# One operation for both heads' level queries, 64-row level products, and exponents with a spare column

### What is the reference?

```python
def step(S, inp):
    rt, dt, kt, vt, at, bt = inp          # dt = exp(w)
    sa = jnp.einsum('bhij,bhj->bhi', S, at)
    S = S * dt[:, :, None, :] + sa[..., None] * bt[:, :, None, :] + vt[..., None] * kt[:, :, None, :]
    y = jnp.einsum('bhij,bhj->bhi', S, rt)
    return (S, y)
```

### What does the change do?

Three things change in the recurrence. The queries' product with the exponentials is one operation over 128 partitions per level, where it was one per head on 64; the tile has no place for the other head's zeros any more. The level products, and the products of r with the unscaled keys, are made per head on 64 rows with 32 columns, where both heads went through 128 rows with 64 columns; the two heads write to different banks, and ScalarE's copy of r by head goes. The exponents of a level are kept once per block with a spare column in front, and the a side and the r side read windows of it one column apart, where a shifted copy of them was made. The merge of all levels waits for one signal after all products. Every engine's list of positions is new.

```diff
-                nc.gpsimd.memset(b.r_t[:, :, :, :], 0.0)
...
-                nc.gpsimd.memset(b.q_lev[:, :, :, :, :, :], 0.0)
-                base = LEVELS * 3 * D
                 for level in range(LEVELS):
-                    begins = b.e_in[:, :, 3 * D * level:3 * D * level + D].rearrange("p r (n m) -> p r n m", m=1 << level)
+                    n, m, first = P // 2 >> level, 1 << level, level_begin(level)
+                    begins = b.e_in[:, :, first:first + n * (m + 1)].rearrange("p r (n m) -> p r n m", m=m + 1)
                     nc.gpsimd.memset(begins[:, :, :, 0:1], 0.0)
-                nc.gpsimd.memset(b.e_in[:, :, base:base + P].rearrange("p r (c s) -> p r c s", s=C)[:, :, :, 0:1], 0.0)
...
+def level_begin(level):
+
+    return sum((P // 2 >> n) * ((1 << n) + 1) + P // 2 for n in range(level))
+
+
+ENDS_AT = level_begin(LEVELS)
+STARTS_AT = ENDS_AT + P
+
+
+def windows(ap):
+
+    return bass.AP(tensor=ap.tensor, offset=ap.offset, ap=[list(ap.ap[0]), [1, 2], list(ap.ap[1]), [1, ap.shape[2] - 1]])
...
-        self.e_in = sb("b_e_in", [P, 2, LEVELS * 3 * D + 2 * P])
-        self.q_lev = sb("b_q_lev", [P, 2, LEVELS, HB, 2, D])
+        self.e_in = sb("b_e_in", [P, 2, STARTS_AT])
+        self.q_lev = sb("b_q_lev", [P, 2, LEVELS, 2, D])
...
-    A_K, R_K = lambda e: 2 * e, lambda e: 2 * e + 1
-    A_B, R_B = lambda e: 4 + 2 * e, lambda e: 4 + 2 * e + 1
+    A_K, R_K, A_B, R_B = lambda e: 4 * e, lambda e: 4 * e + 1, lambda e: 4 * e + 2, lambda e: 4 * e + 3
+    levels_bank = mem.bank12.rearrange("p (e q) -> p e q", e=HB)
...
         mid = left[:, :, m - 1:m].to_broadcast([P, n, m])
-        out = e_in[:, 192 * level:192 * (level + 1)].rearrange("p (q n m) -> p q n m", q=3, m=m)
-        if m > 1:
-            engine.tensor_tensor(out[:, 0, :, 1:m], right[:, :, 0:m - 1],
-                                 left[:, :, m - 1:m].to_broadcast([P, n, m - 1]), ALU.subtract)
-        engine.tensor_tensor(out[:, 1], right, mid, ALU.subtract)
-        engine.tensor_tensor(out[:, 2], mid, left, ALU.subtract)
+        lead = e_in[:, first:first + n * (m + 1)].rearrange("p (n m) -> p n m", m=m + 1)
+        back = e_in[:, first + n * (m + 1):first + n * (m + 1) + D].rearrange("p (n m) -> p n m", m=m)
+        engine.tensor_tensor(lead[:, :, 1:m + 1], right, mid, ALU.subtract)
+        engine.tensor_tensor(back, mid, left, ALU.subtract)
 
     def chunk_exponents(engine, i):
         cum, e_in = a.cum[:, token_slice(i)], a.e_in[:, i % 2]
-        engine.tensor_tensor(by_chunk(e_in[:, base + P:base + 2 * P]),
-                             by_chunk(cum)[:, :, C - 1:C].to_broadcast([P, NC, C]), by_chunk(cum), ALU.subtract)
-        engine.tensor_copy(by_chunk(e_in[:, base:base + P])[:, :, 1:C],
-                           by_chunk(cum)[:, :, 0:C - 1]).then_inc(sem["c_ein"], 1)
+        engine.tensor_tensor(by_chunk(e_in[:, ENDS_AT:ENDS_AT + P]),
+                             by_chunk(cum)[:, :, C - 1:C].to_broadcast([P, NC, C]), by_chunk(cum),
+                             ALU.subtract).then_inc(sem["c_ein"], 1)
...
+    def from_starts(i):
+
+        return a.e_out[:, i % 2, STARTS_AT:STARTS_AT + NC * (C + 1)].rearrange("p (c s) -> p c s", s=C + 1)
...
-            nc.scalar.activation(a.e_out[:, i % 2, 0:base // 2], a.e_in[:, i % 2, 0:base // 2], ACT.Exp)
-            nc.scalar.activation(a.e_out[:, i % 2, base // 2:base + 2 * P], a.e_in[:, i % 2, base // 2:base + 2 * P], ACT.Exp)
-            nc.scalar.activation(a.e_out[:, i % 2, base + 2 * P:base + 3 * P], a.cum[:, token_slice(i)],
+            for part in (slice(0, STARTS_AT // 2), slice(STARTS_AT // 2, STARTS_AT)):
+                nc.scalar.activation(a.e_out[:, i % 2, part], a.e_in[:, i % 2, part], ACT.Exp)
+            nc.scalar.activation(from_starts(i)[:, :, 1:C + 1], by_chunk(a.cum[:, token_slice(i)]),
                                  ACT.Exp).then_inc(sem["c_exps"], 1)
 
-        def r_by_head(i):
+        def block_diagonal(i):
+
             if not has_output(i):
                 return
-            if i >= 2:
-                wait("c_levels_done", at(i - 2))
-            for e in range(HB):
-                last = nc.scalar.copy(a.r_t[head(e), i % 2, e, :], a.ar[head(e), 1, token_slice(i)])
-            last.then_inc(sem["c_r_raw"], 1)
...
-        def level_factors(i, level):
-            return a.e_out[:, i % 2, 192 * level:192 * (level + 1)].rearrange("p (q n m) -> p q n m", q=3, m=1 << level)
+        def query_factors(i, level):
+
+            m, first = 1 << level, level_begin(level)
+            return windows(a.e_out[:, i % 2, first:first + D // m * (m + 1)].rearrange("p (n m) -> p n m", m=m + 1))
+
+        def key_factors(i, level):
+            first = level_begin(level + 1) - D
+            return a.e_out[:, i % 2, first:first + D].rearrange("p (n m) -> p n m", m=1 << level)
...
-                        level_factors(i, level)[:, 2:3].to_broadcast([P, 2, D >> level, 1 << level]), ALU.mult)
+                        key_factors(i, level).unsqueeze(1).to_broadcast([P, 2, D >> level, 1 << level]), ALU.mult)
                 last.then_inc(sem["c_lin"], 1)
             return inputs
 
-        def level_queries(h, *levels):
...
+        def level_queries(*levels):
             def inputs(i):
                 wait("c_exps", at(i))
                 if i >= 2:
@@ -2239,33 +2246,30 @@
                 kinds = 2 if has_output(i) else 1
                 for level in levels:
                     last = nc.vector.tensor_tensor(
-                        a.q_lev[head(h), i % 2, level, h, 0:kinds, :].rearrange("p x (n m) -> p x n m", m=1 << level),
-                        level_side(a.ar[head(h), 0:kinds, token_slice(i)], level, 1),
-                        level_factors(i, level)[head(h), 0:kinds], ALU.mult)
+                        a.q_lev[:, i % 2, level, 0:kinds, :].rearrange("p x (n m) -> p x n m", m=1 << level),
+                        level_side(a.ar[:, 0:kinds, token_slice(i)], level, 1),
+                        query_factors(i, level)[:, 0:kinds], ALU.mult)
...
-            last = nc.vector.tensor_tensor(a.from_start[:, i % 4, 0, :], a.ar[:, 0, token_slice(i)],
-                                           e_out[:, base:base + P], ALU.mult)
+            last = nc.vector.tensor_tensor(by_chunk(a.from_start[:, i % 4, 0, :]), by_chunk(a.ar[:, 0, token_slice(i)]),
+                                           from_starts(i)[:, :, 0:C], ALU.mult)
             if has_output(i):
-                last = nc.vector.tensor_tensor(a.from_start[:, i % 4, 1, :], a.ar[:, 1, token_slice(i)],
-                                               e_out[:, base + 2 * P:base + 3 * P], ALU.mult)
+                last = nc.vector.tensor_tensor(by_chunk(a.from_start[:, i % 4, 1, :]), by_chunk(a.ar[:, 1, token_slice(i)]),
+                                               from_starts(i)[:, :, 1:C + 1], ALU.mult)
...
-                if level < LEVELS - 1:
-                    wait("c_low_levels_done", at(i))
-                else:
-                    wait("c_levels_done", at(i))
+                q = slice(0, 4) if has_output(i) else slice(0, 4, 2)
+                kinds = 4 if has_output(i) else 2
+                wait("c_levels_done", at(i))
...
-        def level_product(level, i):
-            r = i % 2
-            kinds = 2 if has_output(i) else 1
-            for x in range(2):
-                for c in range(NC):
-                    q = a.q_lev[:, r, level, :, 0:kinds, c * C // 2:(c + 1) * C // 2]
-                    out = mem.bank12[chunk(c), P * level + D * x:P * level + D * (x + 1)] \
-                        .rearrange("p (e y m) -> p e y m", e=HB, y=2)[:, :, 0:kinds, :]
-                    last = nc.tensor.matmul(out, a.k_lev[:, r, level, x, chunk(c)], q, start=True, stop=True)
-            return last
-
-        def low_levels(i):
+        def levels(i):
+            r, kinds = i % 2, 2 if has_output(i) else 1
             wait("c_lin", INPUT_STEPS * at(i))
             layers_bank12()
             if i >= 1:
-                wait("c_acc_level", LEVELS * (i - 1) + LEVELS - 1)
-            for level in range(LEVELS - 1):
-                last = level_product(level, i)
-            last.then_inc(sem["c_low_levels_done"], 1)
-
-        def high_level(i):
-            r = i % 2
-            layers_bank12()
-            if i >= 1:
                 wait("c_acc", at(i - 1))
-            last = level_product(LEVELS - 1, i)
+            for level in range(LEVELS):
+                for x in range(2):
+                    first = D * level + C * x
+                    for c in range(NC):
+                        for e in range(HB):
+                            out = levels_bank[chunk(c), e, first:first + C].rearrange("p (y m) -> p y m", y=2)[:, 0:kinds, :]
+                            last = nc.tensor.matmul(out, a.k_lev[head(e), r, level, x, chunk(c)],
+                                                    a.q_lev[head(e), r, level, 0:kinds, c * C // 2:(c + 1) * C // 2],
```

(166 more changed lines are left out.)

128 lines of the change are left out of this document (31 added, 97 removed).

### What did one profiled run look like?

How to read it: one execution, slowest core, us unless ns; L and a number is a source line. 1 busy time by engine, 2 the same in 40 slices (tenths; PEclk the granted TensorE clock), 3 DMA queues, 4 the chain that set the end, 5 groups by cost and what they waited for, 6 DMA issues and landing times. The chain is left out here.

```text
span 580.1 us, 14571 instructions; the slowest of 8 cores (570.1 to 580.1 us)
## 1 busy us (share of the span) xinstructions
PE 470.3 (81%) x5648; PEld 337.0 (58%) x5648; DVE 409.5 (71%) x1091; ACT 302.5 (52%) x913; POOL 301.1 (52%) x414
## 2 busy tenths in 40 slices
PE   1836478999999899898999647798986789877895
PEld 1535135768776567686565235576564467544774
DVE  3453569786669988767753798997668975668754
ACT  0420028767673987842335344653432886166861
POOL 1801557847337669623424497743335584247830
PEclk9956568888888999999999776989879999987999
DMA  8930001100000110100000000000000200010000
GB/s 228 279 86 1 0 19 38 35 21 20 10 1 19 38 37 20 29 2 1 0 2 0 1 3 5 3 3 5 4 2 1 55 20 11 19 36 2 20 10 23
DMA packets 11124, 16.12 MB, mean 28 GB/s; under 512 B 2352, under 2 KB 6320, under 8 KB 10928
## 3 DMA queue, kind: packets, MB, share of 16 engines
q1 hardware_dynamic: 11056, 15.20, 9.9%
HBM read 8.57 MB, written 0.33 MB: 15 GB/s over the span
## 5 line engine op out<-in xcount | busy, mean ns | idle before, releaser
L884 ACT ACTIVATE probs<-logits,neg_max 128x128 f32<-128x128 f32 x208 | 80.9, 393 | 4.2 <-DVE neg_max L505 4.1
L1188 PE MATMUL bank<-wqkv,hT 128*128 128x512 f32 x104 | 62.1, 728 | 15.2 <-DVE rot_s L550 13.2
L335 POOL TENSOR_TENSOR rot_c<-rot_c,rot_s 128x1024 f32<-128x1024 f32 x26 | 61.4, 2361 | 10.9 <-DVE rot_s L550 10.8
L318 POOL TENSOR_TENSOR probs<-probs,sums 128x512 f32<-128x512 f32 x52 | 53.8, 1041 | 21.8 <-DVE sums L517 21.3
L837 ACT ACTIVATE sq<-bank 128x1024 f32<-128x1024 f32 x26 | 26.6, 1022 | 66.3 <-PE bank L1188 66.2
L341 POOL TENSOR_TENSOR rot_c<-rot_c,rnorm 128x1024 f32<-128x1024 f32 x26 | 49.5, 1902 | 11.9 <-ACT rnorm L863 10.1
L1299 PE MATMUL bank<-hnT,w 128*128 128x256 f32 (+1 forms) x168 | 40.7, 382 | 5.6 <-DVE rot_s L550 4.1
L1188 PEld LDWEIGHTS bank<-wqkv,hT 128*128 128x128 f32 x104 | 21.5, 229 | 37.7 <-issue 34.9
L500 DVE TENSOR_TENSOR logits<-bank,mask 128x512 f32<-128x512 f32 x52 | 35.3, 679 | 11.1 <-PE bank L1281 11.0
L884 ACT ACTIVATION_READ_ACCUMULATOR probs<-logits,neg_max 128x1 f32 x208 | 39.6, 190 | 0.0
L505 DVE TENSOR_REDUCE neg_max<-logits 128x4 f32<-128x512 f32 x52 | 35.7, 686 | 1.8
(11 more groups left out here) (300 smaller groups left out, 1176.3 us busy)
## 6 DMA issues: line engine op xcount, KB each, us to landing
v<-v SPq DMA_DIRECT2D x48, 128.0 KB, 2.3
wqkv<-in_wqkv_dram SPq DMA_DIRECT2D x1, 1536.0 KB, 13.7
rope_raw<-in_rope_dram SPq DMA_DIRECT2D x1, 1024.0 KB, 8.6
w<-in_w_dram SPq DMA_DIRECT2D x1, 682.0 KB, 14.2
a_x<-in_x_own_dram SPq DMA_DIRECT2D x2, 256.0 KB, 4.4
x_res<-in_x_ring_dram SPq DMA_DIRECT2D x1, 512.0 KB, 9.9
wo<-in_wo_dram SPq DMA_DIRECT2D x1, 512.0 KB, 14.8
a_weights<-in_a_w_dram SPq DMA_DIRECT2D x1, 448.0 KB, 4.7
```

The lines of the kernel that those rows point to most:

```text
L318: nc.gpsimd.tensor_tensor(f.probs[:, g % 4, heads], f.probs[:, g % 4, heads], f.sums[:, g % 4, 1, heads].unsqueeze(2).to_broadcast([P, H / ...
L335: nc.gpsimd.tensor_tensor(f.rot_c[:, g % 2], f.rot_c[:, g % 2], f.rot_s[:, g % 2], ALU.add).then_inc(sem["rot_summed"], 1)
L884: last = nc.scalar.activation(f.probs[:, g % 4, h, :], f.logits[:, g % 2, h, :], ACT.Exp, bias=f.neg_max[:, g % 4, h:h + 1], accum_out=f.s ...
L1188: last = nc.tensor.matmul(mem.bank12[:, a * 512:(a + 1) * 512], f.hT[:, c0:c0 + P], mem.wqkv[:, s.layer(g), a * 512:(a + 1) * 512], start= ...
```

### How fast was the old version?

| what | us |
| --- | --- |
| kernel, median of 3 runs | 584.14 (583.34 to 584.36) |
| profiled execution | 581.86 |
| its span (slowest core, core 7) | 580.1 |
| spans of the eight cores | 570.1 to 580.1 |
| recurrence in that span, roughly | 326 to 435 |
| busy: TensorE matmul / VectorE / ScalarE / GpSimd | 470.3 / 409.5 / 302.5 / 301.1 |

### Did it help?

Change in run time: +2.6%.

The changed kernel takes 598.6 us (595.8 to 600.3) against 583.7 us for the kernel before: the ratio is 1.0264, with a 95% interval of 1.0229 to 1.0298. That is 15 us slower, where 6 us faster was forecast. (On every chip, fast runs are compared with fast runs.)

The account below looks back on a forecast made before the run. It took VectorE and GpSimd to be nearly full in the recurrence, with the level queries 13.4 us of the chain of waits. 6.7 + 1 - 1 - 0.7 = 6 us off 584.1 gave 578.1 us, range 572.5 to 583.8.

Parts of the forecast that it names:

- VectorE's gain: Level queries, both heads in one operation: half of their 13.4 us on the chain of waits, 6.7 us, should leave.
- GpSimd's start-up gain: Shifted exponents in four of five levels and a copy go; on the path only while first tiles start, about 1 us.
- the 0.7 us that were taken back: Low levels' merge waits for all products; matrix powers, solve and state updates, not shortened, become the limit: 0.7 us less gain.
- TensorE's growth: Output tile's products go from 96 to 192 records, 1.5 us more a tile at 16 ns; mostly off path, charged 1 us.
- The way to end slower: Doubled products without overlap delay the previous tile's powers and states: 6 us lost, at most 4 gained, 586 us; slower given 0.14.

### Why was the prediction wrong?

The prediction was wrong in its direction: it said 6 us faster, 578.1 us with a range of 572.5 to 583.8, and the kernel became 15 us slower, 598.6 us.

**The main cause.** TensorE runs out of instructions. The change doubles the count of its instructions in the level products, from 192 to 384 in a tile with outputs (a product is two weight loads and two matmuls in the records), and they are so short that 256 of them are issued in about 1.2 us. TensorE's stream of instructions arrives in transfers of 16,384 bytes, which are 256 instructions. In the trace, these transfers begin no less than 3.3 us after one another, each lasts 0.9 to 1.4 us there, and TensorE goes on no earlier than 1.3 us after one has landed. So about once a tile TensorE runs dry, nine times in all, for 0.4 to 2.5 us, 15.6 us together, with all inputs present. The Trainium skill, page "Runtime: NRT & Kernel Launch", section "Instruction fetch mechanics", says that instructions come in blocks of 16 KiB, 256 of them, and that the cost of crossing from one block to the next is mostly hidden. The trace agrees on the block, by the nine gaps that all stand at the same place modulo 256; for a burst of products this short the cost is not hidden, as the 15.6 us show.

Two runs show it from both sides, each against the kernel before on its own chip. The kernel before with each product made as two of half the columns, nothing else changed, took 1.0278 (1.0219 to 1.0337) of its time, as much as the whole change (1.0264), and had 11.6 us of such gaps. The changed kernel with half the instructions, each matmul with 128 rows and four times as many columns, took 0.9919 (0.9893 to 0.9945) and had none, although its products hold TensorE longer: 19.0 us on the chain of waits for 13.3. There 256 instructions last 3.4 us, no less than the 3.3 us between transfers.

**VectorE's gain, forecast at 6.7 us: held in mechanism, and lost to another wait.** One operation on 128 rows takes 332 ns where one on 64 took 376, and the queries cost 11.1 us for 25.3. On the chain of waits they went from 13.4 us to 1.4. But with TensorE behind, what VectorE saves no longer reaches the end. That the rest of the change gains shows once the products alone are put back to 128 rows and all the rest of the change is kept: 0.9923 (0.9894 to 0.9952) of the time before, that is 4.5 us faster at 583.7 us. This is near the forecast of 6. That kernel adds the two heads' products together, which the recurrence must not do, so the gain cannot be kept that way.

**GpSimd's start-up gain, forecast at 1 us:** not isolated. It is inside the 4.5 us, and so are the 0.7 us that were taken back because the merge waits for all products and the later steps take over as the limit.

**TensorE's growth, charged at 1 us: the step that failed.** It said that an output tile's products go from 96 to 192 matmul records at 16 ns each, 1.5 us more, with most of them off the path. Three things were wrong.

- It had no term for the supply of instructions: a pace was carried on to 192 matmuls and as many weight loads as if they were always at hand. They were not, and the waits for them are the 15.6 us.
- Off the path the products were only because VectorE held the path, and the same sum took VectorE off it: the level products on the chain went from 2.6 us to 13.7.
- The pace was too slow. The 16 ns were 1.03 us divided by 64 records, which counts the last record's own 0.2 us. From start to start the kernel before has 14.0 ns and the changed kernel 8.6 to 9.4 ns, both at a granted clock of 1.00, so without a gap 192 take 1.8 us where 96 took 1.3: 0.5 us more a tile, not 1.5. The prediction's remark that it would be "much less" if the two heads overlap was nearer. The quicker pace is also what uses up a block sooner.

**The way to end slower, forecast at 586 us:** the prediction's counter-case had the doubled products stand in TensorE's way for 1.5 us in each of eight tiles. That is 12 us and not the 6 that it added, so by its own terms it would have come to 592 us. The place was right; its reason, the length of the products, was not, for they grow by 0.5 us a tile and the gaps do the rest.

**What came on top.** The granted clock of TensorE in the first 38 to 40 us of the products fell from 0.78 to 0.66. With the gaps gone and the burst longer (the products of 128 rows and 128 columns), it was 0.93 over a stretch of 100 us for 0.75 in the changed kernel on the same chip. How many of the 15 us the clock holds was not measured apart, nor whether the gaps lower it. The difference between those two kernels is 19.5 us, and the gaps of the slower one are 15.8.

### What carries over to other kernels?

Count the instructions as well as the columns before splitting a matmul: halving rows and columns brought the pace from 14.0 to about 9 ns for a weight load with its matmul, not to a half or a quarter, and it doubled what has to be fetched. When TensorE idles under "issue" in the midst of a group that waits for nothing, number all its records: gaps whose positions share one remainder modulo 256 are the supply of instructions. Fewer or longer instructions removed them here; spreading them over two groups shrank them and gained nothing. And when a change relieves the engine that bounds a stage, price the work that it moves to another engine as if it stood on the path, as it did here.

### What did the runs show of the hardware?

- TensorE's instructions come in transfers of 16,384 bytes, 256 instructions. In the recurrence a transfer took 0.9 to 1.4 us, successive ones began 3.3 us apart at the closest, and TensorE went on after a gap at the earliest 1.3 us after the landing, 2.2 to 2.8 us after the transfer's start. I had not expected TensorE to be able to outrun this; in its bursts it used 256 instructions in some 1.2 us.
- Pace of a matmul with its weight load (fp32, 32 output rows, granted clock 1.00, start to start): K=128 and 128 columns 26.9 ns, K=128 and 64 columns 14.0, K=128 and 32 columns about 10, K=64 and 32 columns 8.6 to 9.4. Half the columns cost more than half the time, and twice as many instructions.
- VectorE's product took 332 ns on 128 rows and 376 ns on 64.
- The granted clock over the same 100 us of the recurrence was 0.93 with long products and no gaps, 0.82 with 3.0 us of gaps, 0.81 with 11.6 and 0.75 with 15.8, on two chips. Which of the two, the gaps or the products' length, sets it was not tried.
